# The last merge level of a blocked triangular inverse: its masked N becomes a ScalarE copy of 64 partitions into a tile of its own

### Which function is being tuned?

```python
def step(state, xs):                         # attention, token by token, in each head
    q_t, k_t, v_t, g_t, b_t = xs
    state = state * jnp.exp(g_t)[..., None, None]
    kv = jnp.einsum('bhk,bhkv->bhv', k_t, state)
    delta = (v_t - kv) * b_t[..., None]
    state = state + jnp.einsum('bhk,bhv->bhkv', k_t, delta)
    out = jnp.einsum('bhk,bhkv->bhv', q_t, state)
    return (state, out)
...
x = _layernorm(x + attention(x))             # q, k, v: projection, causal conv of 4 taps, silu
x = _layernorm(x + experts(x))               # top 2 of 8, and one shared
```

### What does the change do?

The N of the last level (i = 5) is no longer made by VectorE's multiplication with a mask. ScalarE copies its lower 64 partitions into a new tile last_N, whose upper 64 partitions hold an identity that GpSimd writes once at the start; growx of level 5 reads last_N. The entry ("join", 5, 2) leaves the vector list and enters the scalar list between ("silu", 2, 3) and ("u", 3, 1). All five lists are written anew from another starting entry. For tensor, scalar, vector and GpSimd that gives the same cyclic sequence, but for the join entry. In the sync list the entry "weights" stands elsewhere too: behind flip 1 and ahead of "egs", where it stood behind flip 4.

```diff
     "scalar": [
...
-        ("u", 2, 1), ("tap", 3, 3), ("growx", 4, 2), ("silu", 2, 3), ("u", 3, 1), ("silu", 3, 3), ("growx", 5, 2),
+        ("squares", 1, 3), ("tap", 2, 3), ("turn", 1, 0), ("u", 2, 1), ("tap", 3, 3), ("growx", 4, 2), ("silu", 2, 3),
+        ("join", 5, 2), ("u", 3, 1), ("silu", 3, 3), ("growx", 5, 2), ("vals", 0, 3), ("power", 0, 1),
...
     "vector": [
...
-        ("m", 1, 3), ("s", 2, 1), ("conv", 8, 3), ("conv", 9, 3), ("rhs", 3, 1), ("conv", 10, 3), ("acc", 1, 0),
-        ("join", 5, 2), ("conv", 11, 3), ("x0", 0, 3), ("og", 0, 1),
+        ("conv", 10, 3), ("acc", 1, 0), ("conv", 11, 3), ("x0", 0, 3), ("og", 0, 1), ("join", 0, 3), ("og", 1, 1),
...
     "sync": [
-        ("ecs", 0, 1), ("flip", 5, 0), ("flip", 0, 1), ("flip", 1, 1), ("egs", 0, 3), ("flip", 2, 1), ("flip", 3, 1),
-        ("flip", 4, 1), ("weights", 0, 2),
+        ("flip", 1, 0), ("weights", 0, 2), ("egs", 0, 2), ("flip", 2, 0), ("flip", 3, 0), ("flip", 4, 0),
+        ("ecs", 0, 1), ("flip", 5, 0), ("flip", 0, 1),
     ],
...
+        last_N = sb("last_N", [P, CELLS, P // 2], F16)
...
+            pool.tensor_copy(last_N[0:64], identh[0:64, 0:64].unsqueeze(1).broadcast_to([64, CELLS, 64])).then_inc(s_ident, 1)
...
+                    if i == 5 and n == 0:
+                        pe.wait_ge(s_ident, 1)
                     for x in range(CELLS):
-                        mm = pe.matmul(IB[p][:, x * 64:(x + 1) * 64], XT[:, p, x, :], N[:, p, x, :], start=True, stop=True)
+                        mm = pe.matmul(IB[p][:, x * 64:(x + 1) * 64], XT[:, p, x, :], (last_N[:, x, :] if i == 5 else N[:, p, x, :]),
+                                       start=True, stop=True)
...
+                elif name == "join":
+                    act.wait_ge(s_np[p], level(n, i))
+                    if n > 0:
+                        act.wait_ge(s_xgp[1 - p], level(n - 1, i))
+                    act.activation(last_N[64:, :, :], packed(IB[p], i)[64:, :, 0], ACT.Copy).then_inc(s_n[p], 1)
```

More of the change, by code:

```diff
@@ L31 @@
     "tensor": [
[L32 to L36, removed]
@@ L37 @@
-        ("project", 0, 0), ("solve", 1, 1), ("project", 1, 0), ("write", 1, 1), ("products", 0, 3), ("join", 3, 2),
-        ("ktp", 2, 3), ("read", 2, 1), ("proj", 4, 3), ("growx", 3, 2), ("ktp", 3, 3), ("proj", 5, 3), ("join", 4, 2),
+        ("proj", 0, 3), ("proj", 1, 3), ("gate", 3, 2), ("solve", 0, 1), ("growx", 1, 2), ("turn", 0, 0),
+        ("products", 1, 2), ("turn", 1, 0), ("proj", 2, 3), ("write", 0, 1), ("join", 2, 2), ("ktp", 0, 3),
+        ("ktp", 1, 3), ("proj", 3, 3), ("read", 1, 1), ("growx", 2, 2), ("turn", 2, 0), ("project", 0, 0),
@@ L39 @@
+        ("solve", 1, 1), ("project", 1, 0), ("write", 1, 1), ("products", 0, 3), ("join", 3, 2), ("ktp", 2, 3),
+        ("read", 2, 1), ("proj", 4, 3), ("growx", 3, 2), ("ktp", 3, 3), ("proj", 5, 3), ("join", 4, 2),
         ("turn", 3, 0), ("out", 0, 1), ("solve", 2, 1), ("proj", 6, 3), ("write", 2, 1), ("proj", 7, 3),
         ("project", 2, 0), ("growx", 4, 2), ("read", 3, 1), ("project", 3, 0), ("out", 1, 1), ("join", 5, 2),
-        ("solve", 3, 1), ("out", 2, 1), ("out", 3, 1), ("growx", 5, 2),
+        ("solve", 3, 1), ("out", 2, 1), ("out", 3, 1), ("growx", 5, 2), ("vtp", 0, 3), ("vtp", 1, 3), ("join", 0, 3),
@@ L42 @@
+        ("vtp", 2, 3), ("newton", 0, 2), ("newton", 1, 2), ("growx", 0, 3), ("vtp", 3, 3), ("gate", 0, 3),
+        ("gate", 1, 3), ("gate", 2, 3), ("finish", 0, 2), ("join", 1, 3), ("finish", 1, 2),
     ],
     "scalar": [
-        ("growx", 0, 2), ("vals", 1, 2), ("power", 1, 0), ("zs", 0, 2), ("tap", 0, 3), ("zs", 1, 2), ("growx", 1, 2),
-        ("u", 0, 1), ("silu", 0, 3), ("turn", 0, 0), ("squares", 0, 3), ("tap", 1, 3), ("growx", 2, 2), ("u", 1, 1),
-        ("kraw", 0, 3), ("silu", 1, 3), ("growx", 3, 2), ("squares", 1, 3), ("tap", 2, 3), ("turn", 1, 0),
@@ L47 @@
-        ("u", 2, 1), ("tap", 3, 3), ("growx", 4, 2), ("silu", 2, 3), ("u", 3, 1), ("silu", 3, 3), ("growx", 5, 2),
-        ("vals", 0, 3), ("power", 0, 1),
+        ("tap", 0, 3), ("zs", 1, 2), ("growx", 1, 2), ("u", 0, 1), ("silu", 0, 3), ("turn", 0, 0), ("squares", 0, 3),
+        ("tap", 1, 3), ("growx", 2, 2), ("u", 1, 1), ("kraw", 0, 3), ("silu", 1, 3), ("growx", 3, 2),
+        ("squares", 1, 3), ("tap", 2, 3), ("turn", 1, 0), ("u", 2, 1), ("tap", 3, 3), ("growx", 4, 2), ("silu", 2, 3),
@@ L49 @@
+        ("join", 5, 2), ("u", 3, 1), ("silu", 3, 3), ("growx", 5, 2), ("vals", 0, 3), ("power", 0, 1),
+        ("growx", 0, 3), ("vals", 1, 3), ("power", 1, 1), ("zs", 0, 3),
     ],
     "vector": [
-        ("join", 0, 2), ("og", 1, 0), ("res", 0, 1), ("res", 1, 1), ("tt", 0, 1), ("tt", 1, 1), ("join", 1, 2),
-        ("conv", 0, 3), ("conv", 1, 3), ("conv", 2, 3), ("p", 0, 2), ("s", 0, 1), ("join", 2, 2), ("p", 1, 2),
-        ("rhs", 1, 1), ("conv", 3, 3), ("conv", 4, 3), ("conv", 5, 3), ("acc", 0, 0), ("s", 1, 1), ("join", 3, 2),
@@ L54 @@
-        ("rhs", 2, 1), ("scan", 0, 3), ("scan", 1, 3), ("join", 4, 2), ("conv", 6, 3), ("m", 0, 3), ("conv", 7, 3),
-        ("m", 1, 3), ("s", 2, 1), ("conv", 8, 3), ("conv", 9, 3), ("rhs", 3, 1), ("conv", 10, 3), ("acc", 1, 0),
-        ("join", 5, 2), ("conv", 11, 3), ("x0", 0, 3), ("og", 0, 1),
+        ("tt", 1, 1), ("join", 1, 2), ("conv", 0, 3), ("conv", 1, 3), ("conv", 2, 3), ("p", 0, 2), ("s", 0, 1),
+        ("join", 2, 2), ("p", 1, 2), ("rhs", 1, 1), ("conv", 3, 3), ("conv", 4, 3), ("conv", 5, 3), ("acc", 0, 0),
@@ L57 @@
+        ("s", 1, 1), ("join", 3, 2), ("rhs", 2, 1), ("scan", 0, 3), ("scan", 1, 3), ("join", 4, 2), ("conv", 6, 3),
+        ("m", 0, 3), ("conv", 7, 3), ("m", 1, 3), ("s", 2, 1), ("conv", 8, 3), ("conv", 9, 3), ("rhs", 3, 1),
+        ("conv", 10, 3), ("acc", 1, 0), ("conv", 11, 3), ("x0", 0, 3), ("og", 0, 1), ("join", 0, 3), ("og", 1, 1),
+        ("res", 0, 2), ("res", 1, 2), ("tt", 0, 2),
     ],
     "pool": [
-        ("diag", 0, 2), ("mhi", 0, 2), ("eq", 0, 2), ("mhi", 1, 2), ("pairs", 0, 2), ("keys", 0, 2), ("mlo", 0, 2),
@@ L60 @@
-        ("qe", 0, 1), ("pow", 0, 0), ("ogs", 0, 0), ("ogs", 1, 0), ("kn", 0, 3),
+        ("ogs", 0, 0), ("ogs", 1, 0), ("kn", 0, 3), ("diag", 0, 3), ("mhi", 0, 3), ("eq", 0, 3), ("mhi", 1, 3),
+        ("pairs", 0, 3), ("keys", 0, 3), ("mlo", 0, 3), ("qe", 0, 2), ("pow", 0, 1),
     ],
     "sync": [
-        ("ecs", 0, 1), ("flip", 5, 0), ("flip", 0, 1), ("flip", 1, 1), ("egs", 0, 3), ("flip", 2, 1), ("flip", 3, 1),
-        ("flip", 4, 1), ("weights", 0, 2),
+        ("flip", 1, 0), ("weights", 0, 2), ("egs", 0, 2), ("flip", 2, 0), ("flip", 3, 0), ("flip", 4, 0),
@@ L204, in build_kernel @@
         s_np = [sem(f"s_np{i}") for i in range(2)]
+        s_ident = sem("s_ident")
         s_n = [sem(f"s_n{i}") for i in range(2)]
```

### What did one profiled run look like?

The page is one execution under the profiler, slowest core; times in us unless marked ns, Lnnn a source line. Parts: engine busy times, 40 slices in busy tenths (PEclk is TensorE's granted clock), DMA queues, the critical chain, the costliest instruction groups (busy, mean ns, idle before and its releaser), DMA issues.

```text
span 2249.0 us, 49842 instructions
## 1 busy us (share of the span) xinstructions
PE 2185.4 (97%) x17998; PEld 1734.1 (77%) x17998; DVE 1807.9 (80%) x3299; ACT 1207.0 (54%) x3869; POOL 1173.4 (52%) x1193
## 2 busy tenths in 40 slices
PE   6899999999999999999999999999999999989998
PEld 3687888878888878888888878778888888876665
DVE  5788888888888888888888888888888888874665
ACT  4555555556555556555566655565555565542110
POOL 3455656555656555665555656556565556541000
PEclk9999999999999999999999999999999999999999
DMA  3544444434434344434344444444444343341000
GB/s 112 112 86 100 90 108 82 106 79 94 110 82 108 86 99 92 109 81 110 85 81 111 93 97 92 102 83 109 89 101 88 83 109 90 81 93 47 28 10 19
DMA packets 437604, 198.92 MB, mean 88 GB/s; under 512 B 409840, under 2 KB 415344, under 8 KB 437104
## 3 DMA queue, kind: packets, MB, share of 16 engines
q1 hardware_dynamic: 437360, 195.73, 38.8%
HBM read 92.39 MB, written 2.62 MB: 42 GB/s over the span
## 4 chain that ended last, share of the span: by engine, by line
PE 91%; DMA 5%; DVE 2%; ACT 1%; issue 1%; POOLq 0%; POOL 0%; DVEq 0%; SPq 0%; ACTq 0%
PE bank L992 19%; PE bank L1134 10%; PE bank L1019 8%; PE bank L550 5%; PE bank L1089 5%; PE bank L1116 5%; PE bank L1034 5%; DMA XT<-X 4%; PE bank L1115 4%; PE bank L1077 4%; PE bank L1051 4%; PE bank L1043 4%; PE bank L1099 4%; PE bank L1124 3%; PE bank L1002 3%; PE bank L566 3%
## 5 line engine op out<-in xcount | busy, mean ns | idle before, releaser
L1288 DVE SCALAR_TENSOR_TENSOR conv<-bank,cw_all,conv 128x511 f32<-128x511 f32 (+2 forms) x768 | 565.8, 744 | 83.6 <-ACT conv L1182 74.5
L992 PE MATMUL bank<-xT,w_kh 128*128 128x512 f32 x1024 | 519.0, 599 | 0.4 <-ACT sqj L1205 0.4
L1228 ACT ACTIVATE X<-bank 128x512 f16<-128x512 f32 x384 | 230.7, 601 | 232.4 <-PE bank L1051 227.4
L1182 ACT ACTIVATE conv<-bank,cw_all 128x512 f32<-128x512 f32 x256 | 179.0, 699 | 256.6 <-PE bank L992 256.5
L1319 DVE TENSOR_TENSOR N<-bank,lev 128x512 f16<-128x512 f32 x384 | 261.9, 682 | 35.7 <-PE bank L1043 28.4
L921 POOL TENSOR_SCALAR_AFFINE_SELECT mhiT<-m32T 128x512 f16<-128x512 f32 x128 | 81.9, 640 | 376.3 <-DVE m32T L1300 376.2
L1134 PE MATMUL bank<-wo,ogT 128*128 128x256 f32 x1024 | 264.7, 381 | 0.7 <-ACT ogT L1246 0.7
L1019 PE MATMUL bank<-w_kh,xT 128*128 128x256 f32 x1024 | 243.4, 381 | 0.0
L1019 PEld LDWEIGHTS bank<-w_kh,xT 128*128 128x128 f32 x1024 | 186.1, 191 | 54.9 <-issue 30.1
L1134 PEld LDWEIGHTS bank<-wo,ogT 128*128 128x128 f32 x1024 | 185.7, 192 | 47.8 <-issue 30.1
L1233 ACT ACTIVATE U<-bank 128x256 f32<-128x256 f32 x256 | 100.7, 393 | 184.9 <-PE bank L1089 184.8
(11 more groups left out here) (176 smaller groups left out, 5268.3 us busy)
## 6 DMA issues: line engine op xcount, KB each, us to landing
egb<-rows SPq DMA_DIRECT2D x64, 512.0 KB, 4.0
ecb<-rows SPq DMA_DIRECT2D x64, 512.0 KB, 4.1
w_kh<-w_heads SPq DMA_DIRECT2D x16, 768.0 KB, 4.6
XT<-X SPq DMA_TRANSPOSE x384, 3.1
wo_raw<-w_out SPq DMA_DIRECT2D x16, 256.0 KB, 4.7
xT<-x_cols SPq DMA_DIRECT2D x4, 512.0 KB, 5.5
xT<-gate_up SPq DMA_DIRECT2D x1, 2048.0 KB, 8.1
ecb<-x_rows SPq DMA_DIRECT2D x3, 512.0 KB, 4.1
```

Of the source, the lines that this page charges most:

```text
L992: mm = pe.matmul(PB[j % 2][:, :], w[:, k, g * P:(g + 1) * P], xT[:, k, b * SEQ:(b + 1) * SEQ], start=(k == 0), stop=(k == KT - 1))
L1182: act.activation(conv[:, g, :], PB[i % 2][:, :], ACT.Copy, scale=cw_all[:, head, g * TAPS + 3:g * TAPS + 4]).then_inc(s_tap, 1)
L1228: act.activation(blocks(X[:, p], i, 0), packed(IB[p], i), ACT.Copy).then_inc(s_x[p], 1)
L1288: dve.scalar_tensor_tensor(conv[:, g, m:], PB[j % 2][:, 0:SEQ - m], cw_all[:, head, g * TAPS + 3 - m:g * TAPS + 4 - m], conv[:, g, m:], op ...
```

### How long did it take before?

| | before |
|---|---|
| time, median of three | 2248.9 us |
| time of the profiled execution | 2250.69 us |
| its span | 2249.0 us |
| TensorE (PE) busy | 2185.4 us, 97% |
| VectorE (DVE) busy | 1807.9 us, 80% |
| ScalarE (ACT) busy | 1207.0 us, 54% |
| GpSimd (POOL) busy | 1173.4 us, 52% |
| chain that ended last | PE 91%, DMA 5%, DVE 2%, ACT 1%, issue 1% |
| mean granted TensorE clock | 0.992 |

### What happened to the run time?

New time over old: 0.9966, so close to no change.

The changed kernel takes 2242.67 us, the median of seven runs (2241.59 to 2244.24), beside 2249.17 us for the kernel before in seven runs. The ratio is 0.9966 with a 95% interval of 0.9953 to 0.9978: a small gain, clear of the noise. The profiled execution has a span of 2242.5 us where it had 2249.0.

A forecast was written before the change was run, and what follows sets the result against it. TensorE was taken to bound the kernel, with 13.3 us idle to win. The join at 0, the moved load 8 us less, minus 1 or 2 us for flip 1: 2248.9 - 7 = 2242 us, range 2231 to 2251.

The forecast's parts named there:

- the likeliest case of the forecast: Whole kernel: change within 0.5%, chance 0.61, beside 0.32 for faster and 0.07 for slower by over 0.5%.
- The low end of the range: Whole kernel: the fastest time allowed, 2231 us, in a range of 2231 to 2251 us.
- TensorE bounds the kernel, so only its idle time can be won: From 300 to 1900 us TensorE is busy 1586.66 of 1600 us; only the remaining 13.3 us can be won.
- The join is worth nothing: Last level's N made by ScalarE instead of VectorE: put at 0, as N has 1.3 us to spare.
- The stall moves with the load and becomes shorter: Flip 2 delayed behind the load, not flip 5; TensorE stalls 0.6, not 1.1 us: 8 us less over 16.
- Flip 1 beside the load costs 1 or 2 us: Flip 1, with only 3.9 us, runs beside the moved load: takes 1 or 2 us off the gain.

### Why was the prediction right?

A few names first: a flip is the DMA transpose that renews XT, its number is the merge level; growx and finish are the matmuls of TensorE that read XT; the load is the 1 MB of weights on the same queue; a landing is the time from a DMA's issue to its end.

The forecast was 2242 us for the changed kernel, with a range of 2231 to 2251; it measured 2242.67 us, beside 2249.17 us before. That is 0.34% faster, and the likeliest case of the forecast (0.61) was a change within 0.5%. The low end of the range was wide of what the forecast itself said: 2231 asks for 18 us, where it saw 13.3 us to be won from 300 to 1900 us.

**The main cause.** Most of the gain, 5.3 of 6.5 us, comes from the weights entry that moved in the sync list, and not from the join in the change's name. With that entry alone moved the kernel took 2244.49 us beside 2249.79 (ratio 0.9976, interval 0.9966 to 0.9987). With the join alone it took 2248.39 us (0.9991, interval 0.9980 to 1.0001). In the traces the moved load takes 5.0 us off TensorE's idle time, with the old join (63.6 to 58.6 us) as with the new one (63.0 to 58.0 us).

**TensorE bounds the kernel, so only its idle time can be won.** Right. Its busy time went from 2185.4 to 2184.5 us, and 5.6 of the 6.5 us of the span are idle time that went. VectorE's busy time fell by 36.6 us and ScalarE's rose by 29.9 us, and with the load in its old place this changed the time by 1.4 us at the median, within the noise.

**The join is worth nothing.** This was put at 0, since N had 1.3 us to spare and ScalarE stood idle. In the run with the join alone TensorE was busy 1586.67 of the 1600 us from 300 to 1900 us, and 1586.66 before, and 52 bodies took 1602.0 us, and 1601.6 before. The copy took 0.59 us (forecast about 0.6) and set U back by about 0.1 us (forecast 0.1), which cost no matmul any time. Over the whole span the join takes 0.6 us off TensorE's idle time, with the load in the old place as in the new, so a gain of a us or so isn't excluded.

**The stall moves with the load and becomes shorter.** This was the step that carried the sum: a flip behind 1 MB of weights lands late, flip 5 has 4.1 us until TensorE needs it and flip 2 has 4.7 us, so about 0.6 of 1.1 us would stay each time. It happened so. Behind the load, flip 5 landed in 5.0 us on average in the kernel before, and flip 2 in 4.8 us in the changed one: much the same delay against a longer allowance. (With the join alone flip 5 landed in 4.8 us, and with the load alone flip 2 in 5.0.) The allowances were right: in each of these waits the landing less the wait is 4.1 us for flip 5 and 4.7 for flip 2. The stalls at loads fell from 12.0 us to 5.3 us over the trace. That is two sums over the brackets of TensorE's timeline at the 14 loads from 100 to 1900 us: before, 13 brackets of 0.16 to 1.88 us at finish; after, 7 brackets of 0.31 to 1.32 us at growx. The gain of 6.7 us was forecast as 8, and two terms of that are off. The forecast took all 16 waits of finish from 300 to 1900 us for waits behind a load, and 12 of them were; the run has 14 such loads. And 1.1 and 0.6 us a load were 0.85 and 0.38 us, both too much by about the same, so that their difference, 0.5 us, held. These are single traces: the same sums are 9.5 us with the join alone and 5.0 us with the load alone, a gain of 4.5.

The Trainium skill, "DMA: Bandwidth & Descriptors", section "Queues, rings and completion order", states that on each DMA engine the descriptors of a ring are consumed in ring order. The landings agree: the flip behind the load took 5.9 us in one instance of the changed kernel, with 1.22 us of TensorE's idle time behind it, and the flip issued ahead of each load landed in 3.0 to 3.8 us. Whether the flip is late because it stands behind the load's bytes or because it shares the DMA engines with them, no run here tells apart.

**Flip 1 beside the load costs 1 or 2 us.** This term missed. Flip 1 has only 3.9 us, but it is issued ahead of the load and landed in 3.0 to 3.8 us in all 14 cases; no growx behind it stalled at a load. What took about that much off the gain was something else: waits that don't stand behind a load came out 0.9 us longer in all from 300 to 1900 us (4.1 us, before 3.3), in one trace of each. Such waits stay even with the loads all but removed (3.9 us). In all 47 of them, in six traces, a 16 KB packet of an instruction queue was under way during the flip, which is so for only a third of the flips clear of a load; no run changed these packets, so the cause is argued and not shown. So the sum was right to a us in part by luck: two small errors, 1.3 us too much gain and 1 to 2 us too much cost, stand against each other.

**How far the same mechanism reaches.** With the load between flip 2 and flip 3, and nothing else changed, the kernel took 2238.45 us (0.9945, interval 0.9926 to 0.9963), and with the loads cut to one partition 2238.62 us. No wait stood behind a load in the third place: the flip there landed in 3.4 us on average, where growx of level 4 needs it some 4.7 us after its issue. The change took about half of what the place of the load can give.

### What carries over to other kernels?

Read a diff's lists entry by entry: here a reordering that looked like a mere rotation held most of the effect, in the one entry that didn't rotate with the rest. Where a bulk load shares a queue with small transfers that the bounding engine waits for, list each small transfer's allowance (its issue to its first use) and put the load ahead of one whose allowance exceeds its landing behind the load. Keep a second bulk transfer away from it: the best place here, 2238.45 us, was also the only one without a row load beside the weights. Work taken off an engine that the bounding engine hardly waits for (here 36.6 us of VectorE) is worth little: 1.4 us at the median here, within the noise.

### What was not expected of the hardware?

The median DMA transpose of eight 128x128 tiles lands in 3.0 to 3.1 us, and in 3.7 to 6.0 us when it is issued 2.5 to 3.8 us behind 1 MB of weights with 512 KB of rows between. Behind the 1 MB alone, issued 4.0 to 4.4 us earlier, 11 of 14 landed in 3.0 to 3.3 us and three in 4.5 to 4.7 us. Behind the 512 KB with the weights cut to one partition, the mean of 14 was 3.5 us. So neither load delays a transpose much as placed here, and the two together do, with the row load landing 2.8 to 5.0 us after the transpose is issued and not 0.5 to 1.6. Three places in one list made the difference between a load that stalls TensorE by 0.9 us each time (12.0 us in 14 loads; 9.5 with the join alone), by 0.4 us (5.3 us in 14; 5.0 with the load alone), and not at all.

Transposes are late without a load too, and then mostly a 16 KB packet of an instruction queue is under way: of 637 transposes clear of a load with such a packet 192 took over 3.6 us, of 1349 without one 20. No run changed these packets.
